# Last two stages of a graph kernel: lane one-hots made one stage earlier, two groups loaded early, and a tile's bias and first expert summed on TensorE

## What was changed

- The one-hot of the lanes (`hot`) is built and turned in `gat_gather_experts`, after the last placement of lanes; its buffer, and two of the four group buffers (`early`), now live through both functions, and the expert weights and work arrays lie inside them.
- Groups 0 and 1 are loaded at the end of `gat_gather_experts`.
- In `gat_combine` the tiles of a group are worked in half groups (4 and 3 tiles). For each tile ACT scales the identity matrix by the gate of expert 0 (`diag`), and PE sums in PSUM the bias product and this diagonal times expert 0's rows. DVE adds experts 1 to 3 to the residual rows and then each half group's PSUM.
- The ranking of the scores compares three offsets in place of six pairs; the first part of the gates has 3 groups and the second 4; the stores go by GpSimd's queue. Some semaphores are merged.

```diff
+NB = 4
+BY_PE = 1
...
+    def load_rows(self, eng, to, g):
+        at = slice(g * GT, (g + 1) * GT)
+        rows = [self.y_d[e] for e in range(EXPERTS)] + [self.x2_d]
+        for e, table in enumerate(rows):
+            eng.dma_start(to[:, e], table.rearrange("(t p) d -> p t d", p=P)[:, at, :]).then_inc(self.s_load[g % NB], 16)
...
-        hsrc = sb("hi_src", [P, LANE], I32)
-        hdst = sb("hi_dst", [P, LANE], I32)
+        spare = hot[:].rearrange("p t l -> p (t l)")
+        hsrc, hdst, low_i, far, away = (spare[:, i * LANE:(i + 1) * LANE] for i in range(5))
+        hsrc, hdst, low_i = (x.bitcast(I32) for x in (hsrc, hdst, low_i))
...
+        lent = [x[:].rearrange("p e t d -> p (e t d)") for x in early]
+        at = EXPERTS * KC * HID
+        w1 = lent[0][:, 0:at].rearrange("p (e k n) -> p e k n", e=EXPERTS, k=KC)
+        w2 = lent[0][:, at:at + EXPERTS * HC * D].rearrange("p (e k n) -> p e k n", e=EXPERTS, k=HC)
...
-                for j in range(4, LOW_SPANS):
+                summed(4)
+                sp.wait_ge(s_s, GROUPS * EXPERTS * NS + 1)
+                sp.wait_ge(s_yst, 16 * GROUPS * EXPERTS)
+                for g in range(len(early)):
+                    c.load_rows(sp, early[g], g)
+                for j in range(5, LOW_SPANS):
                     summed(j)
...
+                    V.tensor_tensor(hot[:], bcast(numbers, 1, TILES), bcast(plan.lane[:], 2, P), ALU.is_equal).then_inc(s_hot, 1)
...
+                pe.wait_ge(s_hot, 1)
+                pe.wait_ge(s_ge, GROUPS * EXPERTS * NF + FB)
+                for b in range(BATCHES):
+                    if b >= 2:
+                        pe.wait_ge(s_hotT, b - 1)
+                    for t in range(4 * b, min(4 * b + 4, TILES)):
+                        last = nc.tensor.transpose(psF[b % 2][:, t % 4 * P:(t % 4 + 1) * P], hot[:, t, :], c.ident[:])
+                    last.then_inc(s_hotp, 1)
...
+                for b in range(BATCHES):
+                    act.wait_ge(s_hotp, b + 1)
+                    n = min(4, TILES - 4 * b)
+                    nc.scalar.copy(hot[:, 4 * b:4 * b + n, :].rearrange("p t l -> p (t l)"), psF[b % 2][:, 0:n * P]).then_inc(s_hotT, 1)
...
-        CUT = 4
+        s_far, s_got = c.sem("gc_far"), c.sem("gc_got")
+        CUT = 3
...
-        NB = 4
-        buf = [sb(f"co_rows{i}", [P, EXPERTS + 1, GT, D]) for i in range(NB)]
...
-        gT = hot[0:EXPERTS, 0:GT, :].rearrange("p t l -> p (t l)")
...
+        buf = early + [sb(f"co_rows{i}", [P, EXPERTS + 1, GT, D]) for i in range(len(early), NB)]
+        units = [(g, u0, n) for g in range(GROUPS) for u0, n in HALF]
+
+        gT = hot[0:EXPERTS, 0:8, :].rearrange("p (b t) l -> p b (t l)", b=2)
+        diag = hot[:, 8:8 + 8 * BY_PE, :].rearrange("p (b e t) l -> p b e t l", b=2, e=BY_PE)
...
-                for g in range(GROUPS):
+                for g in range(len(early), GROUPS):
                     if g >= NB:
 
-                        sp.wait_ge(s_out, 16 * (g - NB + 1))
-                    at = slice(g * GT, (g + 1) * GT)
-                    sp.dma_start(buf[g % NB][:, EXPERTS], x2_v[:, at, :]).then_inc(s_load[g % NB], 16)
-                    for e in range(EXPERTS):
-                        sp.dma_start(buf[g % NB][:, e], y_v[e][:, at, :]).then_inc(s_load[g % NB], 16)
+                        sp.wait_ge(s_out[g % NB], 16 * (g // NB))
+                    c.load_rows(sp, buf[g % NB], g)
...
-                                            bass.IndirectOffsetOnAxis(ap=plan.endpos[:, t:t + 1], axis=0)).then_inc(s_num[t // (CUT * GT)], 16)
+                                            bass.IndirectOffsetOnAxis(ap=plan.endpos[:, t:t + 1], axis=0)).then_inc(s_num[int(t >= CUT * GT)], 16)
+
+                for g in range(GROUPS):
+                    pool.wait_ge(s_sum, 2 * g + 2)
+                    pool.dma_start(out_v[:, g * GT:(g + 1) * GT, :], buf[g % NB][:, EXPERTS]).then_inc(s_out[g % NB], 16)
...
-                pe.wait_ge(s_hot, 1)
-                for b in range(BATCHES):
-                    if b >= 2:
-                        pe.wait_ge(s_hotT, b - 1)
-                    for t in range(4 * b, min(4 * b + 4, TILES)):
-                        last = nc.tensor.transpose(ps_gT[:, b % 2 * 512 + t % 4 * P:b % 2 * 512 + (t % 4 + 1) * P], hot[:, t, :], c.ident[:])
-                    last.then_inc(s_hotp, 1)
-                pe.wait_ge(s_hotT, BATCHES)
                 pe.wait_ge(s_lanes, 3)
                 for t in range(TILES):
                     last = nc.tensor.matmul(sel(t), hot[:, t, :], carry[:], start=True, stop=True)
                 last.then_inc(s_sel, 1)
 
                 pe.wait_ge(s_in, 64)
-                for g in range(GROUPS):
-
+
+                def turn_gates(k):
+                    g, u0, n = units[k]
                     pe.wait_ge(s_exp_in, 4 if g < CUT else 7)
-                    if g:
-                        pe.wait_ge(s_gT, g)
-                    for u in range(GT):
-                        last = nc.tensor.transpose(ps_gT[0:EXPERTS, u * P:(u + 1) * P], gates[:, g * GT + u, :], c.ident[:])
+                    if k >= 2:
+                        pe.wait_ge(s_gT, k - 1)
+                    for u in range(n):
+                        last = nc.tensor.transpose(ps_gT[0:EXPERTS, k % 2 * 512 + u * P:k % 2 * 512 + (u + 1) * P],
+                                                   gates[:, g * GT + u0 + u, :], c.ident[:])
                     last.then_inc(s_gTp, 1)
-                    pe.wait_ge(s_gT, g + 1)
-                    if g:
-                        pe.wait_ge(s_sum, g)
-                    for u in range(GT):
-                        last = nc.tensor.matmul(ps_b[:, u * D:(u + 1) * D], gT[:, u * P:(u + 1) * P], b2[:], start=True, stop=True)
-                    last.then_inc(s_bias, 1)
+
+                turn_gates(0)
+                for k, (g, u0, n) in enumerate(units):
+                    ahead = k + 1 < len(units) and (g < CUT) == (units[k + 1][0] < CUT)
+                    if ahead:
+                        turn_gates(k + 1)
+                    at = k % 2 * 1024
+                    pe.wait_ge(s_gT, k + 1)
+                    if k >= 2:
+                        pe.wait_ge(s_sum, k - 1)
+                    else:
+                        pe.wait_ge(s_got, 1)
+                    pe.wait_ge(c.s_load[g % NB], 16 * (EXPERTS + 1) * (g // NB + 1))
+                    pe.wait_ge(s_diag, k + 1)
+                    for u in range(n):
+                        to = ps_b[:, at + u * D:at + (u + 1) * D]
+                        nc.tensor.matmul(to, gT[:, k % 2, u * P:(u + 1) * P], b2[:], start=True, stop=False)
+                        for e in range(BY_PE):
+                            last = nc.tensor.matmul(to, diag[:, k % 2, e, u, :], buf[g % NB][:, e, u0 + u, :], start=False, stop=(e == BY_PE - 1))
+                    last.then_inc(s_part, 1)
+                    if k + 1 < len(units) and not ahead:
+                        turn_gates(k + 1)
 
             @block.scalar
             def _(act):
                 act.wait_ge(s_exp_in, 1)
                 nc.scalar.activation(scale[:], scale[:], ACT.Exp).then_inc(s_exp, 1)
-                for b in range(BATCHES):
-                    act.wait_ge(s_hotp, b + 1)
-                    n = min(4, TILES - 4 * b)
-                    nc.scalar.copy(hot[:, 4 * b:4 * b + n, :].rearrange("p t l -> p (t l)"),
-                                   ps_gT[:, b % 2 * 512:b % 2 * 512 + n * P]).then_inc(s_hotT, 1)
-
-                def turned_gates(g):
-                    act.wait_ge(s_gTp, g + 1)
-                    nc.scalar.copy(gT, ps_gT[0:EXPERTS, 0:GN]).then_inc(s_gT, 1)
+
+                def weights(k):
+                    g, u0, n = units[k]
+                    act.wait_ge(s_exp_in, 4 if g < CUT else 7)
+                    act.wait_ge(s_gTp, k + 1)
+                    if k >= 2:
+                        act.wait_ge(s_part, k - 1)
+                    nc.scalar.copy(gT[:, k % 2, 0:n * P], ps_gT[0:EXPERTS, k % 2 * 512:k % 2 * 512 + n * P]).then_inc(s_gT, 1)
+                    for u in range(n):
+                        for e in range(BY_PE):
+                            last = nc.scalar.activation(diag[:, k % 2, e, u, :], c.ident[:], ACT.Copy, scale=gates[:, g * GT + u0 + u, e:e + 1])
+                    last.then_inc(s_diag, 1)
 
                 for i, T in enumerate(parts):
                     act.wait_ge(s_exp_in, 3 * i + 2)
@@ -2069,14 +2109,9 @@
                     nc.scalar.activation(var[:, T], var[:, T], ACT.Sqrt, bias=c.eps[:], scale=1.0 / HE).then_inc(s_std, 1)
                     act.wait_ge(s_exp_in, 3 * i + 3)
                     nc.scalar.activation(score[:, T], score[:, T], ACT.Exp).then_inc(s_exp, 1)
-                    if i == 0:
-                        turned_gates(0)
-                for g in range(GROUPS):
-                    if g + 1 < GROUPS:
-                        turned_gates(g + 1)
```

(138 more changed lines are left out.)

34 lines of the change are left out of this document (14 added, 20 removed).

## The program it belongs to

```python
agg = segment_sum(h[src] * alpha[:, :, None], dst, M).reshape(M, HEADS * NUM_EXPERTS) + b_gat
scores = _layernorm(agg, ln_gamma, ln_beta).reshape(M, HEADS, NUM_EXPERTS).mean(1)
topk_s, topk_i = jax.lax.top_k(scores, TOP_K)          # TOP_K = 2 of NUM_EXPERTS = 4
w = jax.nn.softmax(topk_s, axis=-1)
for ei in range(NUM_EXPERTS):
    g = jnp.where(topk_i == ei, w, 0.0).sum(-1)
    hh = jax.nn.gelu(x @ W1[ei] + b1[ei], approximate=False)
    out = out + g[..., None] * (hh @ W2[ei] + b2[ei])
x = x + out
```

## The kernel as it stood

| | |
|---|---|
| time, median of 3 runs (lowest to highest) | 2415.36 us (2412.43 to 2418.31) |
| the profiled execution's own time, its span | 2417.71 us, 2415.9 us |
| busy share of the span: PE, DVE, ACT, GpSimd | 78%, 54%, 37%, 64% |
| the last 189 us (`gat_combine`) begin at | 2227.2 us |
| one-hot on DVE | 2227.27, for 6.69 us |
| its turns on PE | 2241.76 to 2251 us |
| selection matmuls on PE, 98 instructions | 2251.5 to 2269.1 us |
| load of `gc_both`, which the lane chain waits for | issued 2227.58, 5.5 us to landing |
| first part of the gates (28 tiles), second part (21 tiles) | 2273.4 to 2295.9, 2309.6 to 2329.2 us |
| last DVE instruction | 2409.28, for 2.02 us |

### One profiled run, no edit

One profiled execution on the slowest core, in us unless ns is written; L12 is line 12 of the kernel. 1 busy time (PEld: TensorE's weight loads), 2 busy tenths in 40 slices (PEclk: granted clock), 3 DMA queues, 4 the chain that ended last, 5 costly groups with the idle time before them and its releaser, 6 DMA issues. The chain is left out here.

```text
span 2415.9 us, 27088 instructions
## 1 busy us (share of the span) xinstructions
PE 1874.4 (78%) x7626; PEld 1286.9 (53%) x7626; DVE 1310.0 (54%) x2553; ACT 900.9 (37%) x1935; POOL 1542.6 (64%) x1568
## 2 busy tenths in 40 slices
PE   3759989878798798879637599999999999910444
PEld 2635655545465465555426477667666766610423
DVE  3337544446575665656679333346364553523499
ACT  3543555553454554555405222332323232301110
POOL 2167777777777777776710477777777777774700
PEclk8879999988899899899865599999999999965555
DMA  4263333343544545453617712222222222111936
GB/s 154 97 253 100 101 103 102 101 136 103 166 137 135 161 138 162 131 166 111 210 45 265 268 41 56 56 79 56 76 59 63 57 75 60 46 42 28 313 130 205
DMA packets 197260, 288.96 MB, mean 120 GB/s; under 512 B 43624, under 2 KB 147911, under 8 KB 195718
## 3 DMA queue, kind: packets, MB, share of 16 engines
q0 software_dynamic: 63792, 121.66, 18.7%
q1 hardware_dynamic: 94918, 120.85, 15.1%
q10 hardware_dynamic: 38416, 44.96, 5.3%
HBM read 201.55 MB, written 85.80 MB: 119 GB/s over the span
## 5 line engine op out<-in xcount | busy, mean ns | idle before, releaser
L787 POOL DMA_INDIRECT ag_msg<-xn_tab,step_src x832 | 827.5, 995 | 259.2 <-issue 245.8
L1666 POOL DMA_INDIRECT edge_rows<-hx_d,gat_src x656 | 635.5, 969 | 207.9 <-issue 207.9
L808 DVE TENSOR_TENSOR acc<-acc,ag_ps 128x257 f32 x832 | 351.9, 423 | 372.3 <-PE ag_ps L1009 261.1
L1009 PE MATMUL ag_ps<-ag_msg,ag_hot 128*128 128x257 f32 x1664 | 455.7, 418 | 71.7 <-DMA ag_msg<-xn_tab,step_src 25.5
L1009 PEld LDWEIGHTS ag_ps<-ag_msg,ag_hot 128*128 128x128 f32 x1664 | 326.2, 206 | 190.6 <-DVE acc L808 70.1
L1839 PE MATMUL ex_psF<-ex_yT,ex_w 128*128 128x448 f32 x896 | 346.6, 544 | 32.1 <-DMA ex_b<-in_b_dram 24.6
L1851 PE MATMUL ex_psY<-ex_w,ex_hh 128*128 128x256 f32 x1568 | 345.4, 381 | 7.3 <-ACT ex_hh L1889 7.2
L1851 PEld LDWEIGHTS ex_psY<-ex_w,ex_hh 128*128 128x128 f32 x1568 | 295.7, 190 | 54.1 <-ACT ex_hh L1889 15.1
L1778 DVE TENSOR_TENSOR hi_one_low<-hi_numbers,hi_low 128x2048 bf16<-128x2048 f32 x64 | 146.3, 2286 | 300.0 <-PE hi_ps L1858 299.9
L1184 ACT ACTIVATE gat_self<-iota_row,step_nloc 128x128 f32<-128x128 f32 x832 | 254.4, 388 | 90.2 <-PE ag_ps L1009 74.7
L1839 PEld LDWEIGHTS ex_psF<-ex_yT,ex_w 128*128 128x128 f32 x896 | 169.4, 191 | 192.1 <-issue 150.8
(11 more groups left out here) (366 smaller groups left out, 2123.0 us busy)
## 6 DMA issues: line engine op xcount, KB each, us to landing
y_d<-ex_yo ACTq DMA_DIRECT2D x28, 896.0 KB, 4.1
co_rows<-y_d SPq DMA_DIRECT2D x28, 896.0 KB, 12.0
ag_msg<-xn_tab,step_src POOLq DMA_INDIRECT x832
xnT<-base_d SPq DMA_DIRECT2D x7, 1792.0 KB, 10.7
edge_rows<-hx_d,gat_src POOLq DMA_INDIRECT x656
base_d<-xnT ACTq DMA_DIRECT2D x7, 1024.0 KB, 8.5
sums_d<-edge_rows SPq DMA_DIRECT2D x5, 1344.0 KB, 4.8
xg<-in_x_dram SPq DMA_DIRECT2D x7, 896.0 KB, 5.4
```

Of the source, the lines that this page charges most:

```text
L787: pool.indirect_dma_start(msg[:, q, u, 0:D], None, c.xn_tab, bass.IndirectOffsetOnAxis(ap=t.idx[:, at:at + 1], axis=0)).then_inc(s_g[q], 16)
L808: V.tensor_tensor(own, own, bank[u % BANKS][:, 0:ROWW], ALU.add).then_inc(s_acc, 1)
L1009: nc.tensor.matmul(bank[u % BANKS][:, 0:ROWW], hot[:, k, u, :], msg[:, k, u, :], start=True, stop=True).then_inc(s_mm, 1)
L1666: pool.indirect_dma_start(G[:, j % RING, w, :], None, c.hx_d, bass.IndirectOffsetOnAxis(ap=plan.idx[:, at + w:at + w + 1], axis=0)).then_i ...
```

## Forecast, written ahead of the run

PE was to limit the outputs: gates from 2263.6 us, plus gates 18.7, three groups 44.5, addition 0.95, gates 21.6, four groups 58.8, addition 0.95, store 4.6, giving 2413.7. Forecast 2413 us, 8 in 10 between 2384 and 2420.

## Timing with the edit

The edit cost 1.1% of the run time.

The changed kernel takes 2442.25 us (median of 8 runs, 2436.97 to 2448.5) against 2415.06 us before (8 runs): a ratio of 1.0114, 95% interval 1.0097 to 1.013. It is slower by 27 us, and 2442 us lies above the forecast range. The profiled execution took 2445.31 us, with a span of 2443.5 us. The last stage begins where it did (2227.4 us, before 2227.2), so all of the loss lies in it.

| part of the last stage, us | before | after |
|---|---|---|
| start of the stage to the first gate instruction | 46.2 | 38.1 |
| both gate passes | 42.2 | 39.6 |
| outputs of seven groups | 95.8 | 128.1 |
| end of the last DVE instruction to the end of the span | 4.6 | 10.3 |
| stage | 188.7 | 216.1 |

A forecast was written before the change was run, and what follows sets the result against it.

The forecast's parts named there:

- The front of the stage: Before the gates: one-hots and their turns move into an idle stretch; gates begin near 2263.6 instead of 2273.4, gaining 10 us.
- The gates: Both gate passes of the last stage: the shorter ranking makes them lose 2 us.
- Who limits: Outputs: DVE needs 11.0 us a group, PE 14.3 us, so PE limits and gives back what the front gained.
- The price of a product: Outputs on PE: seven diagonal products cost 6.3 us, like seven bias products; with 1.65 us of turns, 14.3 us a group.
- The clock: Outputs on PE: granted clock expected at 0.5; four chances in ten for 1.0, or part of it, ending near 2387 us.
- The store: End of the kernel: 4.6 us for the last store; longer on GpSimd's queue was a risk without a size.
- The other side: Slower case, outputs: 0.8 us waiting per half-group unit for ACT or PSUM, or a longer store; about 2425 us, chance 0.13.

## Looking back

### Why the prediction was wrong

The forecast was 2413 us, within 0.2% of before, and the kernel takes 2442.25 us against 2415.06 us. The main cause: in the changed order PE alternates between a bias product (turned gates times the second bias), which is 4 rows high, and a diagonal product (gates of expert 0 on a diagonal times that expert's rows), which is 128 rows high, and at each change of height the weight load of the next product no longer runs beside the matmul ahead of it. A product takes 1.15 us in place of 0.91, a group 17.6 us of PE's time, and PE sets the pace at the low clock, where DVE had needed 13.7 us. With the diagonal products taken back the kernel took 2411.8 us; with the bias product padded to 128 rows, in the same order and with the same result, 2394.8 us, a rise of the clock included.

- **The front of the stage: right, with 2 us too much.** It was said that the one-hots and their turns would vanish into an idle stretch, and that the gates would begin 10 us earlier. They began 7.9 us earlier (2265.5 us after, 2273.4 before). The two missing microseconds are mostly the selection: its 98 matmuls of 25 columns ran wholly at a granted clock of 0.50 and took 21.1 us, where 19.6 had been counted. Before they took 17.4 us, as their first part ran at the clock of 1.0 that the turns just ahead of them had reached (1.00 from 2250 to 2254 us, 0.50 from 2258 us on). So moving the turns away gained their time, but the selection behind them lost 3.7 us through the clock.
- **The gates: right.** The two passes together became 2.6 us shorter, where 2 had been counted.
- **Who limits: right.** It was said that DVE would need 11 us a group, that PE would need more, and that the new product would give back what the front had gained. DVE needs 10.9 us and in most groups waits 6.53 us for PE. But the new product gave back far more than the front had gained.
- **The price of a product: the step that failed.** The sum took 0.91 us for a diagonal product, because a bias product of the same 256 columns took that, and left the bias product at its old price: 14.3 us a group and 105 us for all outputs with their start. It measured 1.15 us for both kinds, and the outputs took 128.1 us, 23 us more: 98 products at 0.24 us are 23.5 us. The row that was read held a run of products of one height, and the sum carried it over to a mixture. That it is the height, and neither the repeated PSUM region nor the product itself, was shown by order and height alone: grouped by height, a product took 0.91 us at the same clock; with neighbouring tiles interleaved, 1.15 us at every change of height and 0.85 elsewhere, though the region did not repeat; at one height throughout, 0.85 us. (The 0.91 us is a mean over a run with a dearer first product; inside a run it is 0.85.)
- **The clock: right in its value, not in its reason.** It was expected to stay at 0.5, because products of full height would fill less than half of PE's time, with four chances in ten for 1.0 and then a time near 2387 us. It stayed at 0.50 through 51 and 69 us of unbroken PE work. But that reason did not hold: the same products, grouped by height, with no larger share of full-height work, reached 1.0 after 23 and 9 us (2404.28 us in all). So the value came out partly by luck. With all products at full height the clock rose after 4 to 6 us (2394.8 us), and DVE then set the pace at 10.8 us a group, near the 11.0 us that had been given for that case. Neither the changed kernel nor the kernel before reached 1.0 in the outputs of its profiled execution.
- **The store: the second term that was mis-sized.** The end was taken over from ACT's queue, 4.6 us; it took 10.3 us from GpSimd's queue. The data landed 4.7 us after issue, and some 5 us followed in which nothing ran. That such a store might take longer had been named as a risk, without a size. With only this store put on SyncE's queue it took 4.9 us.
- **The other side** was named as 0.8 us of waiting in each half group for ACT or PSUM, 11 us in all, with a time of about 2425 us. The 14 half groups lost twice that, 23 us or 1.7 each, and by another mechanism: after the start of each part PE never stood idle for ACT or PSUM, and the time lay inside its products.

The loss adds up: 7.9 us from the front and 2.6 us from the gates gained, 32.3 us in the outputs and 5.7 us at the end lost, 27.5 us in all; the spans differ by 27.6 us.

On weight loads the Trainium skill, "TensorE: Matmul & The Clock Gate", Part 3, "The mechanism", says that PE pulls a weight load ahead of matmuls in flight when the load targets a row group that does not conflict, or the background weight buffer. The traces agree for products of one height, whose loads begin ahead of their matmuls and add nothing (0.85 us a product at the low clock); where a 4-row product meets a 128-row one, the load is not pulled ahead and costs 0.3 us of the 1.15 us.

On the clock the Trainium skill, "TensorE: Matmul & The Clock Gate", Part 1, "What's actually happening", says that "activity releases the throttle". The kernel with all products at full height agrees, where 4 to 6 us of work brought 1.0. The changed kernel does not, by the busy time that its trace shows: PE was busy without a break for 51 and for 69 us at 0.50.

### What to carry to other kernels

Read the price of a matmul from a row whose neighbours are like those it will have: its weight load may be free only beside matmuls of the same height (tested here for 4 against 128 rows alone). When a short contraction (a bias, a few gates) has to be summed with full-height products on PE, either pad it with zero rows or do all short ones and then all full ones; here that was worth 47 us and 38 us against the changed kernel, of which the rise of the clock that came with both is a part. And keep the very last store away from GpSimd's queue, here 5 us.

### What the runs showed of the hardware

- A change of height between neighbouring products (4 rows and 128 rows, 256 columns, float32) cost 0.3 us at a granted clock of 0.50: 1.15 us a product against 0.85.
- Padding a 4-row product to 128 rows cost no time on PE (0.85 us either way) and the granted clock then rose from 0.50 to 1.00 within 4 to 6 us of the first product. Which property of the stream decides that, these runs do not separate: the 4-row and 128-row products reached 1.00 too when they were grouped by height, and the selection, 98 matmuls of full height with 25 columns, stayed at 0.50 for 21.1 us.
- A last store issued by GpSimd ended the span 10.3 us after the last addition, the same store from SyncE 4.9 us after it.
